# Three rows summed by one reduction into PSUM, outputs written from ScalarE, x1 transposed through one bank: the end of a Mamba and mixture-of-experts layer

## The chip, the cores and the metric

The kernel runs on one core of a Trainium2 chip. The metric is the device time of one execution in microseconds. Before the change, three runs took 1794.05, 1794.2 and 1795.5 us; the median is 1794.2 us.

## The reference

One layer over 4096 tokens of width 256. A Mamba block (a selective scan) is added to x and normalised to x1. Then each token goes to 6 of 32 experts and to one shared expert; the weighted sum is added to x1 and normalised again. What the changed part computes is the last lines of this:

```python
x = _layernorm(x + mamba(x))                       # x1
...
_, top_idx = jax.lax.top_k(corrected, TOP_K)       # TOP_K = 6
...
y = jnp.einsum('tei,ehi->teh', hmid, down_proj)
shared_out = silu(x @ shared_gate_w.T) * (x @ shared_up_w.T) @ shared_down_w.T
out = jnp.einsum('teh,te->th', y, combine) + shared_out
...
x = _layernorm(x + out)
```

## The kernel before

All numbers are f32 and every engine has its instruction stream written out by hand; semaphores order the engines, and an engine runs its own stream strictly in order. The Mamba block fills the first 1200 us or so. From there to 1662 us the experts run: 224 tiles of 128 rows that belong to one expert. Each tile's weighted results (128 rows of 256) are scattered by GpSimd to an array `results` in HBM, six rows side by side for each token. None of that is touched.

The part that is changed, called the end here, starts at 1662 us. It works on 8 chunks of 512 tokens (`NCH`), each of 4 tiles of 128 tokens (`TS`), so on 32 tiles (`NT`). Groups for the last normalisation are of 4 tiles as well (`GR`), so group g is chunk g. Two streams meet in `xall`, which holds x1 and becomes the output in place.

- The shared expert, by chunk c. TensorE transposes x1 (L1270, `transposed`), ScalarE copies the two halves out of PSUM (L1358), TensorE multiplies by gate and up weights (L1282), ScalarE takes the silu of the gates (L1365), VectorE multiplies by the ups (`product`, L1544), TensorE multiplies by the down weights (L1292), VectorE adds the 512 rows onto `xall` (`add_shared`, L1549). TensorE issues the transposes of chunk c+1 between the gate and up products of chunk c and its down products. The transposes use two banks of the PSUM tensor `px`, one for each half k of the width.
- The six expert rows of each token, by tile j. SyncE loads 128 x 6 x 256 numbers into one of 8 buffers (`gb`, a view of `wgu`; L1237), GpSimd adds rows 3 to 5 onto rows 0 to 2 (L1432, 768 numbers a partition) and then row 1 onto row 0 (L1435, 256). VectorE adds rows 0 and 2 onto `xall` (L1613, twice), and takes mean and variance (L1615, L1617).

After every fourth tile VectorE prepares mean and variance of the group (L1621, L1622), GpSimd raises the variance to the power -0.5 (`ln_rstd`, L1403, L1405), ScalarE scales the four tiles (`normalise`, L1385) and SyncE stores them (L1242).

The order on each engine is fixed by its loop. VectorE runs `product(c)` ahead of tile 4(c-1)+1, `add_shared(c)` ahead of tile 4(c-1)+3. GpSimd runs `ln_rstd(g)` behind its adds of tile 4(g+1)+2. ScalarE runs `shared(c)`, which holds the two silus of chunk c and the copies for chunk c+1, and `normalise(c-1)` behind it; so the silus of chunk c stand behind `normalise(c-2)`. SyncE issues all 32 loads, each of the last 24 after VectorE's adds on the tile 8 earlier, and only behind them the 8 stores.

Of the kernel before, what the change touches and what calls it, by code (L numbers as in the profile page):

```python
# [20 lines left out]
ALU = mybir.AluOpType  # L21
ACT = mybir.ActivationFunctionType
AX = mybir.AxisListType

P = 128
# [1025 lines left out]
def experts(nc, A, out, after):  # L1051
# [9 lines left out]
    with ExitStack() as ctx:  # L1061
# [3 lines left out]
        def sem(name):  # L1065
            return ctx.enter_context(nc.semaphore(name))
# [37 lines left out]
        gu_ps = ps[:, 0:4].rearrange("p (h a) n -> p h a n", h=HALVES)  # L1104
        dn_ps = ps[:, 4:6].rearrange("p a n -> p (a n)").rearrange("p (t d) -> p t d", d=D)

        tx_ps = px[:, :, 0:D]
        tg_ps, th_ps, td_ps = (ps[:, 2 * i:2 * i + 2, 0:(P if i == 1 else D)] for i in range(3))

# [26 lines left out]
        places_done = sem("places_done")  # L1136
        gathered = [sem(f"gathered{i}") for i in range(GB)]
        thirds = sem("thirds_added")
        halved = sem("halved")
        added = sem("added")  # L1140
        ln_step = sem("ln2_step")
        var_done = sem("var2_done")
# [48 lines left out]
        @block.sync  # L1191
        def _(sp):
            for dst, src in (
                (tile_no[:], A["tile_no"]),
                (beyond[:, NA:], A["tiles"].partition_broadcast(P)),
                (sgu[:], A["sguT"].rearrange("h (k p) n -> p h k n", p=P)),
                (sd[:], A["sdT"].rearrange("h p n -> p h n")),
            ):
                sp.dma_start(dst, src).then_inc(s_c, 16)

            for e in range(0, E, 4):
                sp.dma_start(wgu[:, e:e + 4], A["guT"][:, e:e + 4]).then_inc(s_w, 16)  # L1202
                sp.dma_start(wd[:, e:e + 4], A["dT"][:, e:e + 4]).then_inc(s_w, 16)  # L1203
            after.store_rows(sp, last_q, last_par)

            sp.wait_ge(tab_back, 1)
            for par in range(2):
                sp.wait_ge(after.scattered[par], 16 * TS * TOPK * (NCH - 2) // 2 + 16)

            first_rows = []  # L1210

            def step(i, r):

                if r == 0:
                    first_rows[:] = load_many(mybir.EngineType.SP, tab_row[0:1, 1, bass.ds(LAG + i, 8)], E * CAP - P)
                if valid(i, 0):

                    wait(sp, tx_full, i - XR + 1)

                    sp.sem_inc(after.seen, 1)  # L1220
                    wait(sp, places_done, i - XR + 1)
                    sp.dma_start(xg[:, r % XR, :], rows_d[bass.ds(first_rows[r], P), :]).then_inc(xg_landed[r % XR], 16)
                if isinstance(i, int) and i < NCH:
                    load_x(sp, i)

            def rest():
                sp.wait_ge(tab_back, 2)
                for par in range(2):
                    sp.wait_ge(after.scattered[par], 16 * TS * TOPK * NCH // 2 + 16)

            pipeline(sp, step, between=rest)
            for r in range(YR):
                sp.wait_ge(y_stored[r], 16 * (NTILE // YR))
            for j in range(NT):

                wait(sp, added, 2 * (j - GB + 1))
                sp.dma_start(gb[:, j % GB], res_d[j * P * TOPK:(j + 1) * P * TOPK].rearrange("(p k) d -> p k d", p=P)  # L1237
                             ).then_inc(gathered[j % GB], 16)
            o_d = out.rearrange("(j p) d -> p j d", p=P)
            for j in range(0, NT, GR):  # L1240
                sp.wait_ge(out_done, j + GR)
                sp.dma_start(o_d[:, j:j + GR, :], xall[:, j:j + GR, :]).then_inc(s_out, 16)  # L1242
            sp.wait_ge(s_out, 16 * (NT // GR))

        @block.tensor
        def _(pe):
# [16 lines left out]
            def transposed(c):  # L1263

                pe.wait_ge(s_x[c], 16)

                wait(pe, tr_done, KD * c)
                for k in range(KD):
                    for t in range(TS):
                        mm = pe.transpose(px[:, k, t * P:(t + 1) * P], xall[:, c * TS + t, k * P:(k + 1) * P], ident[:])  # L1270
                    mm.then_inc(tr_full, 1)

            def shared(c, another):
# [70 lines left out]
        @block.scalar  # L1344
        def _(act):
            for m in range(KI):
                after.scalar_task(act, ("GT", m), last_q, last_par, last_use(("GT", m)))
            after.scalar_task(act, ("NORM", 0), last_q, last_par, None)
            for m in range(KD):
                after.scalar_task(act, ("RX", m), last_q, last_par, last_use(("RX", m)))  # L1350
            after.scalar_task(act, ("PROB", 0), last_q, last_par, None)

            def copies(c):
                for k in range(KD):
                    act.wait_ge(tr_full, KD * c + k + 1)

                    wait(act, gu_full, 2 * HALVES * c)
                    act.activation(x1T[:, k, :], px[:, k, :], ACT.Copy).then_inc(tr_done, 1)  # L1358

            def shared(c, another):  # L1360
                for half in range(HALVES):
                    act.wait_ge(gu_full, 2 * (HALVES * c + half) + 1)

                    wait(act, dn_full, c)
                    act.activation(sg[:, half, :], gu_ps[:, half, 0, :], ACT.Silu).then_inc(sg_done, 1)  # L1365
                if another:
                    copies(c + 1)

            def step(i, r):
                if valid(i, 0):  # L1370
                    act.wait_ge(tx_full, i + 1)
                    wait(act, tg_full, i - 1)
                    act.activation(xgT[:, r % 2, :], tx_ps[:, r % 2, :], ACT.Copy).then_inc(xgT_done, 1)  # L1373
                if valid(i, 1):
                    q = (r + 1) % 2
                    act.wait_ge(tg_full, i)
                    wait(act, thm_done, i - 2)
                    act.activation(sg2[:, q, :], tg_ps[:, q, 0:EI], ACT.Silu).then_inc(tsg_done, 1)  # L1378

            pipeline(act, step)  # L1380

            def normalise(g):
                act.wait_ge(rstd_done, g + 1)
                for j in range(g * GR, (g + 1) * GR):
                    act.activation(xall[:, j, :], xall[:, j, :], ACT.Identity, bias=shift[:, j:j + 1],  # L1385
                                   scale=rstd[:, j:j + 1]).then_inc(out_done, 1)


            copies(0)
            done = 0  # L1390
            for g in range(NT // GR):
                while done < min(GR // TS * (g + 1) + 1, NCH):
                    shared(done, done + 1 < NCH)
                    done += 1
                normalise(g)

        @block.gpsimd
        def _(pool):
# [30 lines left out]
            for j in range(NT):  # L1429

                pool.wait_ge(gathered[j % GB], 16 * (j // GB + 1))
                pool.tensor_tensor(gb[:, j % GB, 0:TOPK // 2], gb[:, j % GB, 0:TOPK // 2], gb[:, j % GB, TOPK // 2:],  # L1432
                                   ALU.add).then_inc(thirds, 1)
                pool.wait_ge(thirds, j + 1)
                pool.tensor_tensor(gb[:, j % GB, 0], gb[:, j % GB, 0], gb[:, j % GB, 1], ALU.add).then_inc(halved, 1)  # L1435
                if j % GR == 2 and j > GR:
                    ln_rstd(j // GR - 1)
            ln_rstd(NT // GR - 1)

        @block.vector  # L1440
        def _(ve):
# [159 lines left out]
            for j in range(NT):  # L1601

                if j % TS == 1 and j // TS + 1 < NCH:
                    product(j // TS + 1)
                if j % TS == 3 and j // TS + 1 < NCH:
                    add_shared(j // TS + 1)
                if j % TS == 0:
                    ve.wait_ge(dn_added, j // TS + 1)
                ve.wait_ge(halved, j + 1)
                for k in (0, 2):  # L1610
                    if k > 0:
                        ve.wait_ge(added, 2 * j + 1)
                    ve.tensor_tensor(xall[:, j, :], xall[:, j, :], gb[:, j % GB, k, :], ALU.add).then_inc(added, 1)  # L1613
                ve.wait_ge(added, 2 * (j + 1))
                ve.bn_stats(stats[:, j, :], xall[:, j, :]).then_inc(ln_step, 1)  # L1615
                ve.wait_ge(ln_step, 2 * j + 1)
                ve.bn_aggr(mv[:, j, :], stats[:, j, :]).then_inc(ln_step, 1)  # L1617
                if j % GR == GR - 1:
                    g = slice(j + 1 - GR, j + 1)
                    ve.wait_ge(ln_step, 2 * j + 2)  # L1620
                    ve.tensor_scalar(minus[:, g], mv[:, g, 0], -1.0, None, ALU.mult)  # L1621
                    ve.tensor_scalar(var[:, g], mv[:, g, 1], LN_EPS, None, ALU.add).then_inc(var_done, 1)  # L1622
# [46 lines left out]
```

## Time and profile before

| | |
|---|---|
| median of the runs | 1794.2 us (1794.05 to 1795.5) |
| the profiled execution's own time | 1793.41 us |
| its span | 1791.6 us |
| TensorE busy over the span | 1260.3 us (70%) |
| VectorE busy | 1449.0 us (81%) |
| ScalarE busy | 864.4 us (48%) |
| GpSimd busy | 1160.1 us (65%) |
| the end: first transposes of x1 to the end of the span | 1662.1 to 1791.6 us |

The busy shares over the whole span say little here, as the change touches only the last 130 us. The engines are called PE (TensorE), PEld (TensorE's weight loads), DVE (VectorE), ACT (ScalarE), POOL (GpSimd) and SP (SyncE, whose queue is SPq) in the rows. A timeline row such as `1755.81 2.22 DVE L1613 ... x2` stands for two instructions that follow each other, 2.22 us from the start of the first to the end of the second.

### The profile page before, as it was taken

The numbers are of one execution on the slowest core, as the hardware profiler recorded it, in microseconds if no ns is written. First come the engines' busy times: TensorE is split into PE (matmuls) and PEld (weight loads), VectorE is DVE, ScalarE is ACT, GpSimd is POOL, SyncE is SP. The second block draws the span as 40 slices with busy tenths as digits, with TensorE's granted clock in tenths as the row PEclk, the third lists the DMA queues.
The fourth block names the chain that finished last, engine by engine and source line by source line (L and its number), as shares of the span: only waits on it lengthen the run. The fifth ranks groups of instructions, "written<-read, shape, count | busy, mean of one in ns | idle before, by whom it ended". The sixth has DMA issues, their size and how long they took to land. (4 is left out here: it accounts for less than half of the span.)

```text
span 1791.6 us, 25375 instructions
## 1 busy us (share of the span) xinstructions
PE 1260.3 (70%) x5848; PEld 900.1 (50%) x5911; DVE 1449.0 (81%) x2776; ACT 864.4 (48%) x1722; POOL 1160.1 (65%) x790
## 2 busy tenths in 40 slices
PE   6556576657648567567665665653899999999894
PEld 2334344434435434444443454542677777777552
DVE  3999999999999999999999998963555555555576
ACT  4756566465655555646646554411333333333222
POOL 0645656569749848847956976844576555555786
PEclk8777788789779689778878957755999999999997
DMA  8012002113103202302301310229665555555665
GB/s 274 35 36 83 1 32 70 30 44 123 53 24 110 87 4 98 117 1 73 117 30 32 123 52 19 71 87 410 206 197 182 162 167 167 165 162 161 251 230 192
DMA packets 103881, 200.53 MB, mean 112 GB/s; under 512 B 16497, under 2 KB 63729, under 8 KB 102769
## 3 DMA queue, kind: packets, MB, share of 16 engines
q1 hardware_dynamic: 82768, 133.42, 24.1%
q0 software_dynamic: 21024, 66.09, 9.9%
q8 instruction: 37, 0.61, 0.1%
q14 instruction: 52, 0.42, 0.1%
HBM read 124.74 MB, written 74.71 MB: 111 GB/s over the span
## 5 line engine op out<-in xcount | busy, mean ns | idle before, releaser
L895 POOL TENSOR_TENSOR dbu<-dtu,bb 128x1024 f32<-128x1024 f32 x256 | 603.4, 2358 | 303.4 <-DVE hc L983 298.9
L974 DVE TENSOR_TENSOR_SCAN h<-da_ps,carry,dbu 128x512 f32<-128x512 f32 x512 | 626.9, 1265 | 31.5 <-ACT da_ps L819 24.1
L819 ACT ACTIVATE da_ps<-dt,a_neg 128x512 f32<-128x512 f32 x512 | 348.9, 682 | 332.1 <-DVE h L974 330.2
L722 PE MATMUL y_ps<-identity,hc 128*128 128x128 f32 x2048 | 346.5, 326 | 122.7 <-DVE hc L983 121.9
L1425 POOL DMA_INDIRECT results<-g,place x224 | 214.5, 958 | 183.2 <-issue 102.6
L722 PEld LDWEIGHTS y_ps<-identity,hc 128*128 128x128 f32 x2048 | 311.0, 172 | 38.1 <-issue 23.6
L983 DVE TENSOR_TENSOR hc<-h,cb_ps 128x1024 f32<-128x1024 f32 x256 | 307.3, 1200 | 5.3 <-PE cb_ps L711 2.0
L711 PE MATMUL cb_ps<-bc,sel 128*128 128x512 bf16 x194 | 90.5, 466 | 295.9 <-DVE hc L983 295.8
L711 PEld LDWEIGHTS cb_ps<-bc,sel 128*128 128x128 bf16 x256 | 26.2, 102 | 516.7 <-DVE hc L983 503.3
L1318 PE MATMUL ps<-wgu,gT 128*128 x896 | 233.8, 384 | 0.8 <-DVE gT L1578 0.8
L410 POOL DMA_INDIRECT expert_rows<-x,rows_at x192 | 193.7, 1009 | 60.3 <-issue 40.8
L1373 ACT ACTIVATE gT<-px 128x256 f32<-128x256 f32 x224 | 85.8, 383 | 171.5 <-PE px L1309 169.9
L1578 DVE TENSOR_TENSOR gT<-xr,ps 128x128 f32<-128x128 f32 x224 | 64.5, 288 | 122.2 <-ACT xr L1378 120.5
L1318 PEld LDWEIGHTS ps<-wgu,gT 128*128 128x128 f32 x896 | 153.9, 192 | 13.6 <-issue 1.2
L1335 PE MATMUL ps<-wd,gT 128*128 x448 | 134.4, 382 | 0.0
L699 PE MATMUL px<-u,w_dt 128*128 128x512 f32 x256 | 122.8, 608 | 0.0
L1309 PE MATMUL px<-identity,xg 128*128 128x128 f32 x448 | 88.1, 279 | 42.2 <-issue 27.0
L1378 ACT ACTIVATE xr<-ps 128x128 f32<-128x128 f32 x224 | 62.1, 277 | 111.6 <-PE ps L1318 111.6
L1590 DVE TENSOR_SCALAR g<-ps,weight 128x256 f32<-128x256 f32 x224 | 106.3, 475 | 0.4 <-PE ps L1335 0.3
L1309 PEld LDWEIGHTS px<-identity,xg 128*128 128x128 f32 x448 | 60.6, 142 | 74.8 <-issue 38.8
L826 ACT ACTIVATE carry<-h 128x2 f32<-128x2 f32 x255 | 51.4, 201 | 94.5 <-DVE h L974 93.9
L1571 DVE TENSOR_TENSOR place<-xg,beyond 128x1 uint32 (+1 forms) x224 | 33.8, 151 | 64.0 <-issue 50.0
(197 smaller groups left out, 1790.3 us busy)
## 6 DMA issues: line engine op xcount, KB each, us to landing
xg<-expert_rows SPq DMA_DIRECT2D x224, 160.0 KB
bb<-b_rows SPq DMA_DIRECT2D x128, 256.0 KB, 3.3
wgu<-results SPq DMA_DIRECT2D x32, 768.0 KB, 4.4
wgu<-guT_d SPq DMA_DIRECT2D x8, 1024.0 KB, 23.1
expert_rows<-pads POOLq DMA_DIRECT2D x2, 2560.0 KB, 10.6
xT<-xT_d SPq DMA_DIRECT2D x8, 512.0 KB, 3.9
xr<-x_d SPq DMA_DIRECT2D x8, 512.0 KB, 5.0
x_rows<-x SPq DMA_DIRECT2D x8, 512.0 KB, 4.2
```

Source lines behind the costliest of these rows:

```text
L410: pool.indirect_dma_start(self.rows_d, bass.IndirectOffsetOnAxis(self.rows_at[:, qpar, t, k:k + 1], 0), self.x1[:, qpar, t, :], None).then ...
L699: mm = pe.matmul(out, lhsT, rhs, start=(k == 0), stop=(k == k1 - 1 and last))
L711: pe.matmul(cb_ps[:], sel[:, NST + n:NST + n + 1].to_broadcast([4 * BC, P]), bc3[:, par, :], start=True, stop=True).then_inc(cb_full, 1)
L722: mm = pe.matmul(y_ps[:, t, m * P:(m + 1) * P], hc[:, s % 2, m, t * P:(t + 1) * P], ident[:], is_transpose=True, start=(s % NST == 0 and m ...
L819: act.activation(da_ps[:, m, :], dt[:, par, mt, :], ACT.Exp, scale=a_neg[:, mt, n:n + 1]).then_inc(da_full, 1)
L895: pool.tensor_tensor(dbu[:, s % 2], dtu[:, MH * half:MH * (half + 1), :], bb[:, n, :].unsqueeze(1).to_broadcast([P, MH, CH]), ALU.mult).th ...
L974: ve.tensor_tensor_scan(h[:, s % HR, m, :], da_ps[:, m, :], dbu[:, s % 2, m, :], carry[:, n, m0 + m:m0 + m + 1], ALU.mult, ALU.add).then_i ...
L983: ve.tensor_tensor(hc[:, s % 2], h[:, s % HR], cb_ps[:].unsqueeze(1).to_broadcast([P, MH, CH]), ALU.mult).then_inc(hc_done, 1)
L1309: mm = pe.transpose(tx_ps[:, r % 2, k * P:(k + 1) * P], xg[:, r % XR, k * P:(k + 1) * P], ident[:])
L1318: mm = pe.matmul(tg_ps[:, q, :], xgT[:, q, k * P:(k + 1) * P], wgu[:, bass.ds(e, 1), k, :], start=(k == 0), stop=(k == KD - 1))
L1335: pe.matmul(td_ps[:, q, :], hT[:, q, :], wd[:, bass.ds(e, 1), :], start=True, stop=True).then_inc(td_full, 1)
L1425: pool.indirect_dma_start(res_d, bass.IndirectOffsetOnAxis(place[:, slot:slot + 1], 0), yb[:, slot, :], None).then_inc(y_stored[slot], 16)
```

## The change

The sum of three rows is now one instruction of VectorE, a tensor_reduce over the three, written to a bank of PSUM (`px[:, 1]`, two slots of 256 in turn); one addition puts it onto `xall`. GpSimd's second addition is gone. As the bank was one of the two of the transposes, both halves of x1 are now transposed through `px[:, 0]`, and the second half's transposes wait for ScalarE's copy of the first. `normalise` moves back on ScalarE: behind `shared(c)` stands `normalise(c-3)`, and the last three or four follow the last chunk. `ln_rstd(g)` on GpSimd stands one group later. The stores go from SyncE's queue to ScalarE's, one behind each `normalise`. The loads wait for the reduction (`third_sum`) of the tile 8 earlier.

```diff
+        row_sum = px[:, 1].rearrange("p (r d) -> p r d", d=D)
...
-                wait(sp, added, 2 * (j - GB + 1))
+                wait(sp, third_sum, j - GB + 1)
                 sp.dma_start(gb[:, j % GB], res_d[...]).then_inc(gathered[j % GB], 16)
-            o_d = out.rearrange("(j p) d -> p j d", p=P)
-            for j in range(0, NT, GR):
-                sp.wait_ge(out_done, j + GR)
-                sp.dma_start(o_d[:, j:j + GR, :], xall[:, j:j + GR, :]).then_inc(s_out, 16)
...
-                wait(pe, tr_done, KD * c)
                 for k in range(KD):
+                    wait(pe, tr_done, KD * c + k)
                     for t in range(TS):
-                        mm = pe.transpose(px[:, k, t * P:(t + 1) * P], xall[:, c * TS + t, k * P:(k + 1) * P], ident[:])
+                        mm = pe.transpose(px[:, 0, t * P:(t + 1) * P], xall[:, c * TS + t, k * P:(k + 1) * P], ident[:])
...
-                    act.activation(x1T[:, k, :], px[:, k, :], ACT.Copy).then_inc(tr_done, 1)
+                    act.activation(x1T[:, k, :], px[:, 0, :], ACT.Copy).then_inc(tr_done, 1)
...
+                act.wait_ge(out_done, GR * (g + 1))
+                act.dma_start(o_d[:, g * GR:(g + 1) * GR, :], xall[:, g * GR:(g + 1) * GR, :]).then_inc(s_out, 16)
...
-            done = 0
-            for g in range(NT // GR):
-                while done < min(GR // TS * (g + 1) + 1, NCH):
-                    shared(done, done + 1 < NCH)
-                    done += 1
+            for c in range(NCH):
+                shared(c, c + 1 < NCH)
+                if c - 3 >= 0:
+                    normalise(c - 3)
+            for g in range(NCH - 3, NT // GR):
                 normalise(g)
...
-                pool.wait_ge(thirds, j + 1)
-                pool.tensor_tensor(gb[:, j % GB, 0], gb[:, j % GB, 0], gb[:, j % GB, 1], ALU.add).then_inc(halved, 1)
-                if j % GR == 2 and j > GR:
-                    ln_rstd(j // GR - 1)
-            ln_rstd(NT // GR - 1)
+                if j % GR == 2 and j > 2 * GR:
+                    ln_rstd(j // GR - 2)
+            for g in range(NT // GR - 2, NT // GR):
+                ln_rstd(g)
...
-                ve.wait_ge(halved, j + 1)
-                for k in (0, 2):
-                    if k > 0:
-                        ve.wait_ge(added, 2 * j + 1)
-                    ve.tensor_tensor(xall[:, j, :], xall[:, j, :], gb[:, j % GB, k, :], ALU.add).then_inc(added, 1)
-                ve.wait_ge(added, 2 * (j + 1))
+                ve.wait_ge(thirds, j + 1)
+                ve.tensor_reduce(row_sum[:, j % 2, :], gb[:, j % GB, 0:TOPK // 2].rearrange("p k d -> p d k"), AX.X,
+                                 ALU.add).then_inc(third_sum, 1)
+                ve.wait_ge(third_sum, j + 1)
+                ve.tensor_tensor(xall[:, j, :], row_sum[:, j % 2, :], xall[:, j, :], ALU.add).then_inc(added, 1)
+                ve.wait_ge(added, j + 1)
                 ve.bn_stats(stats[:, j, :], xall[:, j, :]).then_inc(ln_step, 1)
```

ScalarE, the second to fourth chunk of the end, before: `sg` is a silu of the shared expert, `x1T` a copy of a transposed half, `xall` a tile normalised.

```order
L1365 ACTIVATE sg<-ps 128x512 [waits gu_full] x2
L1358 ACTIVATE x1T<-px 128x512 [waits gu_full,tr_full] x2
L1365 ACTIVATE sg<-ps 128x512 [waits dn_full,gu_full] x2
L1358 ACTIVATE x1T<-px 128x512 [waits gu_full,tr_full] x2
L1385 ACTIVATE xall<-xall,xr 128x256 [waits rstd2_done]
L1385 ACTIVATE xall<-xall,xr 128x256 x3
L1365 ACTIVATE sg<-ps 128x512 [waits dn_full,gu_full] x2
```

ScalarE from the same place, after (the line numbers are two lower there).

```order
L1363 ACTIVATE sg<-ps 128x512 [waits gu_full] x2
L1356 ACTIVATE x1T<-px 128x512 [waits gu_full,tr_full] x2
L1363 ACTIVATE sg<-ps 128x512 [waits dn_full,gu_full] x2
L1356 ACTIVATE x1T<-px 128x512 [waits gu_full,tr_full] x2
L1363 ACTIVATE sg<-ps 128x512 [waits dn_full,gu_full] x2
L1356 ACTIVATE x1T<-px 128x512 [waits gu_full,tr_full] x2
L1363 ACTIVATE sg<-ps 128x512 [waits dn_full,gu_full] x2
L1356 ACTIVATE x1T<-px 128x512 [waits gu_full,tr_full] x2
L1383 ACTIVATE xall<-xall,xr 128x256 [waits rstd2_done]
L1383 ACTIVATE xall<-xall,xr 128x256 x3
L1386 DMA out_d<-xall 128x4x256 [waits out_done]
L1363 ACTIVATE sg<-ps 128x512 [waits dn_full,gu_full] x2
```

The first normalisation stood in front of the silus of chunk 2; now it stands behind those of chunk 3, and a store follows it. TensorE, one chunk of the end, before: gate and up products (L1282), transposes of the next chunk (L1270), down products (L1292).

```order
L1282 MATMUL ps<-x1T,sgu 128x512 [waits hm_done]
L1282 MATMUL ps<-x1T,sgu 128x512 x3
L1270 MATMUL px<-identity,xall 128x128 [waits tr_done,x1_landed5]
L1270 MATMUL px<-identity,xall 128x128 x7
L1292 MATMUL ps<-sd,sg 128x256 [waits dn_added,hm_done]
L1292 MATMUL ps<-sd,sg 128x256 x7
```

TensorE at the same place, after.

```order
L1280 MATMUL ps<-x1T,sgu 128x512 [waits hm_done]
L1280 MATMUL ps<-x1T,sgu 128x512 x3
L1268 MATMUL px<-identity,xall 128x128 [waits tr_done,x1_landed5]
L1268 MATMUL px<-identity,xall 128x128 x3
L1268 MATMUL px<-identity,xall 128x128 [waits tr_done]
L1268 MATMUL px<-identity,xall 128x128 x3
L1290 MATMUL ps<-sd,sg 128x256 [waits dn_added,hm_done]
L1290 MATMUL ps<-sd,sg 128x256 x7
```

The eight transposes are now two groups of four with a wait for ScalarE's copy (`tr_done`) between them.

## Rows read from the trace of the kernel before

**Rows 1.** Who waited for whom, 1660 to 1792 us: waiter, awaited, us, times, longest.

```profile
ACT xall L1385 <- POOL xr L1405: 77.0, 8, 12.2
...
DVE sg L1544 <- ACT sg L1365: 15.9, 6, 2.7
```

**Rows 2.** Timeline, one chunk: start, duration, engine, line, operation, count, [idle before, releaser].

```profile
1752.34 1.28 DVE L1544 TENSOR_TENSOR sg<-sg,ps 128x512 f32<-128x512 f32 x2 [2.64 <-ACT sg L1365]
...
1753.54 1.68 DVE L1613 TENSOR_TENSOR xall<-xall,wgu 128x256 f32<-128x256 f32 x2
...
1754.90 1.99 POOL L1432 TENSOR_TENSOR wgu<-wgu 128x768 f32<-128x768 f32 x1
...
1755.81 2.22 DVE L1613 TENSOR_TENSOR xall<-xall,wgu 128x256 f32<-128x256 f32 x2
...
1758.63 1.19 DVE L1549 TENSOR_TENSOR xall<-xall,ps 128x1024 f32<-128x1024 f32 x1
...
1759.73 1.28 DVE L1613 TENSOR_TENSOR xall<-xall,wgu 128x256 f32<-128x256 f32 x2
...
1762.04 1.12 POOL L1403 TENSOR_TENSOR xr<-xr 128x4 f32<-128x4 f32 x1 [1.31 <-DVE xr L1622]
...
1763.48 2.07 ACT L1385 ACTIVATE xall<-xall,xr 128x256 f32<-128x256 f32 x4 [9.73 <-POOL xr L1405]
...
1766.06 1.28 DVE L1544 TENSOR_TENSOR sg<-sg,ps 128x512 f32<-128x512 f32 x2 [2.64 <-ACT sg L1365]
```

**Rows 3.** Groups by shape, 1660 to 1792 us: count, busy us, mean ns, idle before.

```profile
L1432 POOL TENSOR_TENSOR wgu<-wgu 128x768 f32<-128x768 f32 x32 | 60.6, 1893 | 5.7 <-DMA wgu<-results 5.7
...
L1435 POOL TENSOR_TENSOR wgu<-wgu 128x256 f32<-128x256 f32 x32 | 25.0, 780 | 2.5
```

**Rows 4.** Timeline, VectorE, the last tiles.

```profile
1781.49 0.85 DVE L1613 TENSOR_TENSOR xall<-xall,wgu 128x256 f32<-128x256 f32 x2
1782.38 0.43 DVE L1615 BATCH_NORM_STATS2 xr<-xall 128x6 f32<-128x256 f32 x1
...
1782.94 0.85 DVE L1613 TENSOR_TENSOR xall<-xall,wgu 128x256 f32<-128x256 f32 x2
```

**Rows 5.** Groups by shape of two of VectorE's reductions, whole span.

```profile
L518 DVE TENSOR_REDUCE msum<-chosen 128x32 f32<-128x128 f32 x8 | 3.0, 371 | 1.2 <-DVE rows_at L516 0.9
...
L478 DVE TENSOR_REDUCE rs<-prob 128x4 f32<-128x128 f32 x8 | 2.1, 262 | 0.5 <-ACT prob L379 0.5
```

**Rows 6.** Groups by shape, 1660 to 1792 us, VectorE with one operand in PSUM.

```profile
L1544 DVE TENSOR_TENSOR sg<-sg,ps 128x512 f32<-128x512 f32 x16 | 10.5, 684 | 27.0 <-ACT sg L1365 15.9 <-PE ps L1282 11.2
L1549 DVE TENSOR_TENSOR xall<-xall,ps 128x1024 f32<-128x1024 f32 x8 | 9.6, 1204 | 6.4 <-PE ps L1292 6.4
```

**Rows 7.** Timeline, the first two chunks of the end.

```profile
1662.81 1.08 ACT L1358 ACTIVATE x1T<-px 128x512 f32<-128x512 f32 x2 [3.22 <-PE px L1270]
...
1670.92 1.04 PE L1270 MATMUL px<-identity,xall 128*128 128x128 f32 x8
...
1671.56 1.09 ACT L1358 ACTIVATE x1T<-px 128x512 f32<-128x512 f32 x2 [1.56 <-PE px L1270]
1671.93 3.72 PE L1292 MATMUL ps<-sd,sg 128*128 128x256 f32 x16
...
1675.69 1.22 DVE L1549 TENSOR_TENSOR xall<-xall,ps 128x1024 f32<-128x1024 f32 x1 [3.81 <-PE ps L1292]
...
1682.63 0.69 DVE L1544 TENSOR_TENSOR sg<-sg,ps 128x512 f32<-128x512 f32 x1 [2.75 <-PE ps L1282]
1683.23 2.60 DVE L1613 TENSOR_TENSOR xall<-xall,wgu 128x256 f32<-128x256 f32 x2
```

**Rows 8.** Timeline, the last chunk's down products and the last statistics.

```profile
1767.40 6.78 PE L1292 MATMUL ps<-sd,sg 128*128 128x256 f32 x16 [3.14 <-DVE sg L1544]
...
1784.58 0.16 DVE L1622 TENSOR_SCALAR xr<-xr 128x4 f32<-128x4 f32 x1
```

**Rows 9.** Stretch after 1770 us: length, busy by engine, clock, DMA share, GB/s.

```profile
1770.00:1780.00 10.00, 4.18 (x11) 2.96 (x10) 7.82 (x17) 1.30 (x3) 6.71 (x7) 0.67 0.38 134
```

More of the change, by code:

```diff
@@ L1138, in experts @@
         thirds = sem("thirds_added")
-        halved = sem("halved")
+        third_sum = sem("third_summed")
         added = sem("added")
@@ L1386, in normalise @@
                                    scale=rstd[:, j:j + 1]).then_inc(out_done, 1)
+                act.wait_ge(out_done, GR * (g + 1))
+                act.dma_start(o_d[:, g * GR:(g + 1) * GR, :], xall[:, g * GR:(g + 1) * GR, :]).then_inc(s_out, 16)
+            o_d = out.rearrange("(j p) d -> p j d", p=P)
             copies(0)
-            done = 0
-            for g in range(NT // GR):
-                while done < min(GR // TS * (g + 1) + 1, NCH):
-                    shared(done, done + 1 < NCH)
-                    done += 1
+            for c in range(NCH):
[3 more added lines that the diff above has]
+            for g in range(NCH - 3, NT // GR):
                 normalise(g)
```

## The prediction, made before the changed kernel was run

> **What bounds the end now.** I read the table of waits of the last 130 us first, then the timeline of one chunk, then the groups by shape. The waits show a ring: ScalarE's normalisations wait 77.0 us for GpSimd, and VectorE's products wait 15.9 us for ScalarE's silus [rows 1]. The timeline shows it in order of time [rows 2]: VectorE has the variances of a group ready, for which GpSimd had waited 1.31 us, GpSimd starts L1403 at 1762.04 (1.12 us), ScalarE normalises from 1763.48 for 2.07 us, and behind that stand the silus for which VectorE's product had waited 2.64 us when it starts at 1766.06. One chunk takes 13.72 us, from product to product (1752.34 to 1766.06).
>
> VectorE's part of these 13.72 us: the two products take 1.20 from start to the next instruction's start (1752.34 to 1753.54), L1549 takes 1.10 (1758.63 to 1759.73), the two small instructions at a group's end about 0.27 (the last tile starts at 1782.94 and would be over after 1.45, as the one before it [rows 4]; L1622 ends at 1784.74 [rows 8], some 0.08 us of it overlapping what would follow). With the wait of 2.64 that leaves 8.5 us for four tiles, 2.13 us each.
>
> A tile undisturbed takes 1.45 us (1781.49 to 1782.94, rows 4): two additions 0.89, statistics 0.46, aggregate 0.10. It takes longer when GpSimd works: the pair of additions took 2.22 us while L1432 ran from 1754.90 to 1756.89 and L1435 behind it [rows 2], against 0.85 with GpSimd idle [rows 4]. So two things can be won: 2.64 us a chunk from the ring, and 0.68 us a tile from the disturbance.
>
> **What the change removes.** GpSimd's second addition goes: 32 times 780 ns, 25.0 us [rows 3]. GpSimd is not the bound by itself, so this shortens nothing directly. It now needs about 1.9 us a tile and has up to eight buffers of lead on VectorE, so VectorE doesn't wait for it, nor for the loads.
>
> The ring is opened. The silus of chunk c stand behind normalise(c-4) instead of normalise(c-2), as the order of ScalarE shows, and ln_rstd one group later on GpSimd: VectorE is more than four tiles, over 10 us, past the variances in question when it needs the silus. I take the whole 2.64 us a chunk as gone. What is late next is VectorE's own work, or TensorE.
>
> The disturbance goes as well: no instruction of VectorE's tile reads two operands from SBUF any more. The trace has L1549 and L1544, one operand in PSUM, at a mean of 1204 and 684 ns [rows 6], though GpSimd works beside them, as L1403 and the additions do in rows 2. [...]
>
> **What the reduction costs.** This is the term on which all rests, and the trace has no reduction of 768 numbers. It has two of 128 [rows 5]. L478 sums 32 neighbours into each of 4 results: 262 ns. L518 sums 4 numbers that lie 128 bytes apart into each of 32 results: 371 ns. The new one sums 3 numbers 1024 bytes apart into each of 256 results, so it is of L518's kind. VectorE's slope for numbers read in a row is 1.02 ns (L1549 less L1544, 520 ns for 512 [rows 6]). Three readings of the 109 ns between L518 and L478:
> - the distance costs: 1.02 + 109/128 = 1.87 ns a number, then 371 + 640 x 1.87 = 1.57 us;
> - the distance doubles the time of a number, 2.04 ns, and the fixed part is smaller: 371 + 640 x 2.04 = 1.68 us;
> - each result costs: 109/28 = 3.9 ns a result, then 262 + 640 x 1.02 + 252 x 3.9 = 1.90 us.
>
> The lower end, with no price for either, is 262 + 640 x 1.02 = 0.91 us. I take 1.70 us, as the middle one of the three, and keep 0.91 and 1.90 as ends. The Trainium skill has a sentence for each end. SBUF — State Buffer, in its note on cachelines ahead of the DMA setup-cost knee, says that an access that moves to another 16-byte line pays a penalty; L518 agrees. VectorE: DVE Perf Modes, the perf-mode tier table, gives tensor_reduce one element per cycle, from SBUF and PSUM alike, by which the reduction comes out at the lower end.
>
> **VectorE's tile after.** Reduction 1.70 + 0.03 to the addition that waits for it, then addition 0.46, statistics 0.46, aggregate 0.10 as above. The addition's one operand in PSUM costs nothing: L1549 and L1544 leave a fixed part of 164 ns, and 164 + 256 x 1.02 is 0.43, as now. Sum 2.75 us a tile, against 2.13 on average before. A chunk: 4 x 2.75 + 1.20 + 1.10 + 0.27 = 13.57 us, against 13.72. What the ring gives back, the longer tile takes.
>
> **The single bank.** The second half's transposes now wait for the first copy. At the start: first copy 1662.81 to 1663.35, the next four transposes reach ScalarE 0.64 us later (1670.92 to 1671.56 [rows 7]), the second copy ends at 1664.6 instead of 1663.9, so the gate products start 0.75 late. Around chunk 0's end: transposes at 1671.67, copy 1672.31 to 1672.85, second four issued until 1673.4, where L1292 stood at 1671.93: 1.46 us late. L1549 follows after 3.76, at 1677.15; the second product of chunk 1 after another 6.94 (1675.69 to 1682.63), at 1684.1; VectorE is at tile 1 at 1684.7 instead of 1683.23. VectorE waits for TensorE there before and after, so this 1.46 is on the path. From chunk 2 on TensorE needs 12.25 us a chunk (6.97 gate and up products, 1.72 transposes, 3.56 down products), under 13.57, and the price is hidden by VectorE; without that cover it would be 0.7 us a chunk.
>
> **The sum.** From 1684.7: 31 tiles x 2.75 = 85.3; six pairs of products 7.2; seven L1549 7.7; eight group ends 2.2; and a wait for the last down products. These took 6.8 us (1767.40 to 1774.21 [rows 8]) after an idle of 3.14 us, with the granted clock at a mean of 0.67 of the full 2.4 GHz in the stretch from 1770 [rows 9]; two tiles lie beside them, 5.5 us, which leaves 1.3. Together 103.7: VectorE ends at 1788.4 instead of 1784.74, 3.6 us later. What follows (GpSimd, ScalarE, the last store) is the same four tiles and one store, now from ScalarE's queue; I take 0, within 0.3 either way. The earlier stores share the DMA engines with loads that have a lead, so they cost nothing. The profiled execution of 1793.4 becomes 1797.0. The median of the runs is 0.8 above that execution: 1797.8 us.
>
> **The forecast and its rivals.**
> 1. The forecast: the reduction costs 1.57 to 1.90 us. With s for its time in us, the forecast moves by 31 us per us of s: 1.57 gives 1793.8, 1.90 gives 1804.0. This is the likeliest case, 72 in 100.
> 2. The reduction takes one element per cycle, 0.91 us, or little more. A tile is 1.96, a VectorE chunk 10.4, and TensorE becomes the bound with 12.25. Down products of chunk 7: gate products of chunk 1 start at 1676.95, plus 6 x 12.25 + 6.97 + 0.9 = 1758.3; L1549 at 1762.1, five tiles and a group end 11.2: 1773.3, 11.4 us earlier, 1782.8. A reduction of 1.3 us gives about 1785. For it: the rule by which this operation has one speed. Against it: L518's 109 ns. 20 in 100.
> 3. TensorE idles more often, between its two groups of transposes too, and its clock stays low in every chunk: down products take 6.8 us in every chunk (as in rows 8) where two tiles cover 5.5. VectorE waits 1.3 in six more chunks: 7.8 us, 1805.6. It decides once the down products take over 5.5 us. For it: an idle of 3.14 us before the last down products did this already [rows 8, 9]. Against it: VectorE's chunk is as long as before, so TensorE's idle is too. 6 in 100.
> 4. The ring isn't opened, since some wait keeps the silus behind a normalisation of the same lap. Then 2.64 stays in six chunks: plus 15.8, 1813.6. Against it: the order of ScalarE. 2 in 100.
>
> **How the numbers follow.** A measurement here can tell about 0.2% from no change, 3.6 us. My first case lies on that bound: of its 72, 36 fall within it, 34 above, 2 below. Case 2 is faster with its 20, cases 3 and 4 slower with 8. Faster 0.22, same 0.36, slower 0.42. The predicted time is 1797.8. The likeliest case's own range is 1793 to 1804; as the other sign holds a fifth, the range goes down to case 2: 1783 to 1804.
>
> **What would show it.** The reduction's mean, at 1.57 to 1.90 us, is the first row to look at; at 0.9 the forecast is wrong by case 2. The additions behind it at 0.43 us, whatever GpSimd does, show that the disturbance is gone; L1432 near 1.81 us too. The product's wait for ScalarE (L1544 before) should be gone, with VectorE busy nearly throughout from 1685 on. L1549 of chunk 0 near 1677.2 shows the price of the single bank. A wait of L1549 for TensorE in every chunk would be case 3.

## The result, and the profile after

The changed kernel takes 1784.03 us in the median of four runs (1783.78 to 1785.03), the kernel before 1794.85 in the four runs beside it (1794.05 to 1797.2). The ratio is 0.9939 (95% interval 0.9921 to 0.9956): 0.6% faster. The prediction was 1797.8 us with a range from 1783 to 1804, and 0.42 on slower, 0.36 on the same, 0.22 on faster. So 3.6 us slower than the 1794.2 us of before was forecast, and 10.8 us faster was measured. The time lies within the range only because the range was stretched down for the second case, and on the side that had the smallest chance.

The profiled execution has a span of 1783.2 us against 1791.6. The two traces don't reach the end at the same time: the first transposes of x1 start at 1662.12 before and at 1664.85 after, 2.7 us ahead of the changed part. That is chance: two more traces of the changed kernel, with instructions added only behind its end, have them at 1662.75 and 1664.33. So I compare lengths of the end, from there to VectorE's last statistics: 122.6 us before (1662.12 to 1784.74), 111.5 after (1664.85 to 1776.35), 11.1 us less. That agrees with the medians, 10.8 apart. What follows those statistics takes 6.9 us in both traces.

The waits of the end in the changed kernel (waiter, awaited, us, times, longest), to be held against [rows 1]:

```profile
ACT sg L1363 <- PE ps L1280: 48.9, 16, 4.6
POOL wgu L1433 <- DMA wgu<-results: 28.7, 15, 5.8
...
DVE sg L1545 <- PE ps L1280: 15.2, 8, 6.6
ACT xall L1383 <- POOL xr L1406: 13.3, 3, 6.5
...
DVE xall L1550 <- PE ps L1290: 6.4, 7, 4.5
...
PE px L1268 <- ACT x1T L1356: 5.5, 8, 0.7
```

ScalarE's 77.0 us of waiting for GpSimd are down to 13.3, and VectorE's waits for ScalarE are gone. Who waits for whom has turned round: VectorE's products wait for TensorE eight times (three before), VectorE's L1550 waits for TensorE in seven of eight chunks (four before), and TensorE waits for ScalarE's copy eight times. One chunk of the timeline, as in [rows 2]:

```profile
1704.15 1.22 DVE L1550 TENSOR_TENSOR xall<-xall,ps 128x1024 f32<-128x1024 f32 x1 [0.32 <-PE ps L1290]
...
1707.64 1.03 DVE L1612 TENSOR_REDUCE px<-wgu 128x256 f32<-128x768 f32 x1
1708.14 1.81 POOL L1433 TENSOR_TENSOR wgu<-wgu 128x768 f32<-128x768 f32 x1 [1.20 <-DMA wgu<-results]
1708.71 0.42 DVE L1615 TENSOR_TENSOR xall<-px,xall 128x256 f32<-128x256 f32 x1
...
1711.09 0.69 DVE L1545 TENSOR_TENSOR sg<-sg,ps 128x512 f32<-128x512 f32 x1 [0.69 <-PE ps L1280]
...
1712.11 0.65 PE L1268 MATMUL px<-identity,xall 128*128 128x128 f32 x4 [0.69 <-ACT x1T L1356]
1712.60 3.62 PE L1290 MATMUL ps<-sd,sg 128*128 128x256 f32 x16
...
1716.05 7.03 PE L1280 MATMUL ps<-x1T,sgu 128*128 128x512 f32 x16
1716.25 1.22 DVE L1550 TENSOR_TENSOR xall<-xall,ps 128x1024 f32<-128x1024 f32 x1 [0.32 <-PE ps L1290]
```

A chunk takes 12.10 us (1704.15 to 1716.25) instead of 13.72; this time from one chunk to the next is called a lap below. TensorE is the bound: gate and up products, four transposes, a wait of 0.69 for the copy, four transposes, down products. The groups by shape say why VectorE is not the bound (count, busy us, mean ns, idle before):

```profile
L1433 POOL TENSOR_TENSOR wgu<-wgu 128x768 f32<-128x768 f32 x32 | 57.9, 1814 | 29.4 <-DMA wgu<-results 28.7
...
L1290 PE MATMUL ps<-sd,sg 128*128 128x256 f32 x128 | 29.1, 380 | 0.9 <-DVE sg L1545 0.9
...
L1612 DVE TENSOR_REDUCE px<-wgu 128x256 f32<-128x768 f32 x32 | 32.9, 1028 | 0.0
```

The reduction takes 1.03 us, not 1.70. GpSimd's addition takes 1814 ns, no longer disturbed, against 1893 [rows 3].

### The profile page after: what moved, and what is told of

Read it like the earlier page. It is cut to its first block and busy times, and to the rows that moved or that the text cites. A ratio compares the mean times of both kernels' runs of the same rounds, so it can differ in the third digit from the quotient of the medians.

```text
span 1783.2 us, 25343 instructions
## 1 busy us (share of the span) xinstructions
PE 1254.5 (70%) x5848; PEld 894.6 (50%) x5911; DVE 1450.1 (81%) x2776; ACT 866.3 (49%) x1722; POOL 1132.4 (64%) x758
## 5 line engine op out<-in xcount | busy, mean ns | idle before, releaser
L1426 POOL DMA_INDIRECT results<-g,place x224 | 214.7, 959 | 183.3 <-issue 102.7
L1316 PEld LDWEIGHTS ps<-wgu,gT 128*128 128x128 f32 x896 | 154.2, 192 | 13.8 <-issue 1.3
```

What stands on the lines that cost most here:

```text
L1316: mm = pe.matmul(tg_ps[:, q, :], xgT[:, q, k * P:(k + 1) * P], wgu[:, bass.ds(e, 1), k, :], start=(k == 0), stop=(k == KD - 1))
L1426: pool.indirect_dma_start(res_d, bass.IndirectOffsetOnAxis(place[:, slot:slot + 1], 0), yb[:, slot, :], None).then_inc(y_stored[slot], 16)
```

## The experiments

Three questions: what the order brings and what the sum; whether the rest of the prediction's sum was right, with only the reduction mis-sized; and what a reduction costs. After them come variants that beat both kernels. Each was timed beside the kernel of before on the same chip, but not all on one chip. "The end" is the length from the first transposes of x1 to VectorE's last statistics in the profiled execution. It leaves out the part ahead, whose length differs by up to 3.2 us between these traces (the first transposes start between 1661.6 and 1664.9), so small differences between variants are read from it and not from the medians. In the diffs, "..." stands for code left out, and some lines are joined or told in short.

| kernel | median us | ratio to before, 95% | end us |
|---|---|---|---|
| before | 1794.2 to 1795.4 | | 122.6 |
| changed kernel | 1784.0 | 0.9939 (0.9921 to 0.9956) | 111.5 |
| order alone | 1785.8 | 0.9954 (0.9938 to 0.9971) | 111.9 |
| sum and single bank alone | 1789.7 | 0.9972 (0.9961 to 0.9983) | 116.8 |
| sum into SBUF, two banks | 1789.5 | 0.9976 (0.9965 to 0.9986) | 116.7 |
| two x1T buffers | 1782.0 | 0.9928 (0.9911 to 0.9944) | 109.9 |
| down products split | 1781.9 | 0.9929 (0.9912 to 0.9945) | 109.6 |
| ... and two additions in the tail | 1779.8 | 0.9916 (0.9900 to 0.9933) | 105.3 |
| ... and small instructions on GpSimd | 1775.1 | 0.9890 (0.9873 to 0.9906) | 102.7 |
| reduction over four rows | 1809.7 | 1.0085 (1.0068 to 1.0102) | 136.6 |

### The order alone

```diff
 (kernel before)
-            for g in range(NT // GR): ... shared(done) ...; normalise(g)
+            for c in range(NCH): shared(c); if c >= 3: normalise(c - 3)   # the rest behind
-                if j % GR == 2 and j > GR: ln_rstd(j // GR - 1)
+                if j % GR == 2 and j > 2 * GR: ln_rstd(j // GR - 2)
+                act.dma_start(o_d[...], xall[...])                        # stores from ScalarE
```

> The sums, the banks and GpSimd's two additions as before; only the order is the new one: normalise(c-3) behind shared(c) on ScalarE, ln_rstd one group later on GpSimd, stores from ScalarE. Theory A (the ring of waits was the bound of before, and opening it gives the gain): VectorE's wait for ScalarE, 2.64 us a chunk, is gone, the lap falls from 13.72 us to what the next bound asks. TensorE asks 11.44, GpSimd with both additions 4 x 2.75 + 1.3 = 12.3, so 12.3 a chunk and about 1785 us. Theory B (the gain comes from the cheap sum, and the order alone gives little since VectorE's tiles stay disturbed at 2.13 us or more): 1790 or more, VectorE without idle.

Measured: 1785.8 us, the end 111.9. That is theory A. Almost the whole gain is there without any reduction. Groups by shape of the end in this kernel:

```profile
L1431 POOL TENSOR_TENSOR wgu<-wgu 128x768 f32<-128x768 f32 x32 | 61.6, 1926 | 5.8 <-DMA wgu<-results 5.8
...
L1613 DVE TENSOR_TENSOR xall<-xall,wgu 128x256 f32<-128x256 f32 x64 | 51.1, 798 | 1.1
```

and two of VectorE's additions of the shared rows in its timeline, one lap apart:

```profile
1716.42 1.19 DVE L1549 TENSOR_TENSOR xall<-xall,ps 128x1024 f32<-128x1024 f32 x1
...
1728.84 1.19 DVE L1549 TENSOR_TENSOR xall<-xall,ps 128x1024 f32<-128x1024 f32 x1
```

The lap is 12.42 us, near the 12.3 expected from GpSimd's work. But that GpSimd is the bound is not shown. The stretch from 1700 to 1760 us (length, busy of TensorE, its weight loads, VectorE, ScalarE, GpSimd, clock, DMA share, GB/s):

```profile
1700.00:1760.00 60.00, 55.53 (x190) 32.94 (x188) 57.79 (x103) 19.81 (x38) 58.12 (x49) 1.00 0.85 285
```

GpSimd is busy 58.1 of 60 us and VectorE 57.8, and VectorE waits for nobody in this stretch: GpSimd is four to six tiles ahead of it. So the lap is VectorE's own work, with its additions held up by GpSimd's even more than before (798 ns against 736 in the kernel of before).

### The sum and the single bank alone

```diff
 (changed kernel, with the loops of before on ScalarE and GpSimd, stores from SyncE)
+            for g in range(NT // GR): ... shared(done) ...; normalise(g)
+                if j % GR == 2 and j > GR: ln_rstd(j // GR - 1)
```

> The new sum and the single bank with the order of before on ScalarE, GpSimd and SyncE. Theory A: the ring is still closed; its lap is product 1.2, L1549 1.1, 0.2, GpSimd and ScalarE 4.1, and three tiles, now of 2.07 us: 12.8 us against 13.72 before and 12.10 in the changed kernel. Six laps and 1.5 us lost at the start: 1789 to 1791 us. Theory B: the sum does it all, 1784 us, as the changed kernel.

Measured: 1789.7 us, the end 116.8, laps of 12.91. Theory A again. The ring is still there, only shorter:

```profile
ACT xall L1387 <- POOL xr L1407: 64.4, 8, 9.9
POOL xr L1405 <- DVE xr L1624: 41.8, 8, 9.1
...
DVE sg L1545 <- ACT sg L1367: 11.5, 6, 1.9
```

So the order brings 10.7 us of the end by itself, the sum 5.8 by itself, both together 11.1. They don't add up, since each leads to another bound: the ring 12.91, VectorE's additions beside a busy GpSimd 12.42, TensorE with one bank 12.10.

### What a reduction costs

```diff
 (changed kernel, behind the last statistics on VectorE)
+            red(so[:, 0:256], g3.rearrange("p k d -> p d k"))                      # 3 numbers 1024 bytes apart
+            red(so[:, 0:256], g768.rearrange("p (d k) -> p d k", k=3))             # 3 neighbours
+            ...                                                                    # 384, 4 apart, 4 neighbours, 32, 6 apart
```

> The changed kernel with 24 reductions more at the end of VectorE's stream, each shape three times, into an unused buffer. Measured is the duration of one. Theory A (the 109 ns of L518 over L478 are paid once per instruction): 256 results of 3 apart 1.03 us, 128 results of 3 apart 0.63, 32 of 4 apart 0.37, 256 results of 6 apart 1.81; which of the others pay it tells what for: 32 results of 4 neighbours 0.37 if it is the number of results, 0.26 if the distance; 4 results of 32 numbers 16 bytes apart the other way round. Theory B (the price is per number or per result, and something else made the reduction of the changed kernel cheap, as its output in PSUM): into SBUF 256 results of 3 apart take 1.57 to 1.90 us.

The answers for single instructions give the duration three times (minimum, median, maximum of one):

```profile
L1637 DVE TENSOR_REDUCE sg<-wgu x1: 1032/1032/1032, 1775.2 to 1775.2; 128x256 f32<-128x768 f32 x1
L1637 DVE TENSOR_REDUCE sg<-wgu x1: 953/953/953, 1777.4 to 1777.4; 128x256 f32<-128x768 f32 x1
...
L1637 DVE TENSOR_REDUCE sg<-wgu x1: 368/368/368, 1782.2 to 1782.2; 128x32 f32<-128x128 f32 x1
...
L1637 DVE TENSOR_REDUCE sg<-wgu x1: 286/286/286, 1783.4 to 1783.4; 128x32 f32<-128x128 f32 x1
...
L1637 DVE TENSOR_REDUCE sg<-wgu x1: 286/286/286, 1784.4 to 1784.4; 128x4 f32<-128x128 f32 x1
...
L1637 DVE TENSOR_REDUCE sg<-wgu x1: 2739/2739/2739, 1789.3 to 1789.3; 128x256 f32<-128x1536 f32 x1
```

In this order: 3 apart, 3 neighbours, 4 at 128 bytes (the shape of L518), 4 neighbours, 32 neighbours, 6 at 1024 bytes. The number of results costs nothing (286 for 32 results and for 4). The output in PSUM has no part in it (1032 into SBUF, 1028 into PSUM). But theory A fell as well: neighbours cost (953 - 286)/640 = 1.04 ns a number, and 6 apart should then take 1.75 us and took 2.74, so a distance does cost per number, 0.64 ns there and (368 - 286)/128 = 0.64 in L518's shape, but (1032 - 953)/768 = 0.10 with three. A second series told apart what makes the three cheap.

```diff
+            for k in (2, 3, 4, 5, 6):
+                red(so[:, 0:128], flat[:, 0:k, 0:128].rearrange("p k d -> p d k"))  # 1024 bytes apart
+            ...                                                                     # 128 and 2048 bytes apart, 24 at 16 bytes
```

> The changed kernel with 28 more reductions at the end of VectorE's stream, each shape twice. Measured are the durations. From the first such run: neighbours cost 1.04 ns a number and a fixed 0.15 us, a distance adds 0.64 ns a number where 4, 6 or 32 numbers make a result, 0.10 where 3 do. Theory A (it depends on how many numbers make a result): 2 and 3 rows of 128 take 0.42 and 0.59 us, 4, 5 and 6 rows 1.01, 1.22 and 1.44, whether the rows lie 1024, 2048 or 128 bytes apart. Theory B (it depends on the distance or on where rows lie): 3 numbers at 2048 bytes, or 24 numbers at 16 bytes, come out on the other side.

```profile
L1636 DVE TENSOR_REDUCE sg<-wgu x1: 423/423/423, 1776.3 to 1776.3; 128x128 f32<-128x256 f32 x1
L1636 DVE TENSOR_REDUCE sg<-wgu x1: 593/593/593, 1776.7 to 1776.7; 128x128 f32<-128x384 f32 x1
...
L1636 DVE TENSOR_REDUCE sg<-wgu x1: 1021/1021/1021, 1779.1 to 1779.1; 128x128 f32<-128x512 f32 x1
L1636 DVE TENSOR_REDUCE sg<-wgu x1: 1232/1232/1232, 1780.1 to 1780.1; 128x128 f32<-128x640 f32 x1
...
L1636 DVE TENSOR_REDUCE sg<-wgu x1: 1446/1446/1446, 1782.6 to 1782.6; 128x128 f32<-128x768 f32 x1
...
L1636 DVE TENSOR_REDUCE sg<-wgu x1: 592/592/592, 1790.1 to 1790.1; 128x128 f32<-128x384 f32 x1
L1636 DVE TENSOR_REDUCE sg<-wgu x1: 1018/1018/1018, 1790.7 to 1790.7; 128x128 f32<-128x512 f32 x1
...
L1636 DVE TENSOR_REDUCE sg<-wgu x1: 686/686/686, 1793.5 to 1793.5; 128x128 f32<-128x512 f32 x1
```

The first five are 2, 3, 4, 5 and 6 numbers 1024 bytes apart into 128 results. The step from 3 to 4 is 0.43 us, the others 0.17 and 0.21. Then 3 and 4 numbers at 2048 bytes: the same as at 1024; the last, 4 neighbours, 0.69. At 128 bytes it went the same way (261, 368, 421 ns for 3, 4, 5 into 32 results), and at 16 bytes, where only many numbers per result were tried, they are dear too (375 ns for 32 numbers into each of 4 results, 286 as neighbours). Theory A of this run holds: what counts is whether a result takes up to three numbers or four and more. Why that is so no run here shows.

### The reduction at the predicted size

```diff
-                ve.tensor_reduce(row_sum[:, j % 2, :], gb[:, j % GB, 0:TOPK // 2]...
+                ve.tensor_reduce(row_sum[:, j % 2, :], gb[:, j % GB, 0:4]...
```

> The changed kernel with a reduction over four rows instead of three (row 3, already added once, is counted again, so the output differs): 1024 numbers, and by the run on reductions a distance costs 0.64 us per 1000 numbers more from four on, so 1.79 us instead of 1.03. This puts the reduction where the prediction had it. If the rest of the prediction's sum holds, with 31 us per us of reduction: 1797.8 + 2.8 = 1800.6 us, VectorE's lap 13.9, no waits for TensorE in the laps. If something else in the sum was wrong too, the time is elsewhere, by as much.

This kernel's output is not the layer's, as row 3 is counted twice; only its time is of use. Measured: 1809.7 us, where 1800.6 was expected, and 14.3 over the kernel before beside it; the end is 136.6 us, 13.9 longer. In this kernel the reduction took more than expected, and another instruction did too (groups by shape, VectorE):

```profile
L1612 DVE TENSOR_REDUCE px<-wgu 128x256 f32<-128x1024 f32 x32 | 61.4, 1919 | 0.0
...
L1623 DVE TENSOR_SCALAR xr<-xr 128x4 f32<-128x4 f32 x8 | 6.1, 758 | 0.3
```

With 1.92 us the prediction's sum has VectorE end 3.6 + 31 x 0.22 = 10.4 us later than before (1804.6 us in its own terms). L1623, the minus of the means, takes 8 x 0.59 = 4.7 us over its usual 0.17. The sum's wait of 1.3 us for the last down products did not occur, as the longer tiles cover them. 10.4 + 4.7 - 1.3 is 13.8, against 13.9 measured. So the rest of the sum holds but for these two terms, and L1623 is the one that I had not thought disturbable. VectorE's wait for TensorE was gone from the laps, as the sum had it.

The clock of the prediction's third case shows here as well. In three chunks TensorE idled 2.1 to 3.4 us ahead of the down products, and they took 5.41 us instead of 3.62 to 3.72:

```profile
1731.43 5.41 PE L1290 MATMUL ps<-sd,sg 128*128 128x256 f32 x16 [3.42 <-DVE sg L1545]
```

The granted clock was 0.68 of the full one in these 5.41 us. VectorE did not wait, since two tiles of 2.97 us lie beside the products.

### The single bank

Sum into SBUF, two banks for the transposes:

```diff
-        row_sum = px[:, 1]...
+        row_sum = wgu[:]...[:, GB * TOPK * D:GB * TOPK * D + 2 * D]...
-                        mm = pe.transpose(px[:, 0, ...
+                        mm = pe.transpose(px[:, k, ...
```

> The changed kernel with the reduction written to SBUF and both banks given back to the transposes. If the single bank costs its 0.65 us a chunk on TensorE (lap 12.10) and the addition, now with two operands in SBUF, is not held up by GpSimd: lap 11.45, 1779.5 us. If the addition is held up while L1433 (1.81 us) runs, as the additions of before were, by 0.4 us a tile on average: VectorE's lap 10.9 + 1.6 = 12.5, 1785 to 1788 us.

Measured: 1789.5 us, the end 116.7, worse than with the single bank. The addition had two operands in SBUF again and was held up (timeline, GpSimd and VectorE):

```profile
1730.30 1.80 POOL L1433 TENSOR_TENSOR wgu<-wgu 128x768 f32<-128x768 f32 x1 [3.01 <-DMA wgu<-results]
1730.44 1.95 DVE L1615 TENSOR_TENSOR xall<-wgu,xall 128x256 f32<-128x256 f32 x1
```

1.95 us for an addition of 0.43: it starts in GpSimd's 1.80 and ends behind it. Its mean was 800 ns, 0.37 us a tile over the undisturbed one, as expected. The time is above the 1785 to 1788 expected; L1623, held up here too (455 ns on average), is a part of that. The place of the sum in PSUM is worth more than the bank costs.

The other way is to keep PSUM for the sum and make TensorE's order hide the copy. Two x1T buffers, so that the copies needn't wait for the chunk's products:

```diff
+        x1Ts = [x1T, x1T2]
                     for half: gate and up products with x1Ts[c % 2]
+                    if another: transposed(c + 1, (half,))
```

> The changed kernel with two x1T buffers in turn; the transposes of the next chunk's first half stand between the two halves of the gate and up products, those of the second half behind them, each copied at once. TensorE then doesn't wait for a copy: lap 11.44 instead of 12.10 us, seven laps, 1779.5 us. If TensorE is not the bound of the changed kernel, 1784.

Measured: 1782.0 us, the end 109.9, a lap of 11.88 instead of the expected 11.44. The wait for the copy went, but the first half's transposes had also covered TensorE's wait for the second product; in their new place they don't:

```profile
1719.23 0.60 PE L1271 MATMUL px<-identity,xall 128*128 128x128 f32 x4
1719.50 0.69 DVE L1548 TENSOR_TENSOR sg<-sg,ps 128x512 f32<-128x512 f32 x1 [0.89 <-PE ps L1283]
...
1720.24 3.72 PE L1293 MATMUL ps<-sd,sg 128*128 128x256 f32 x16 [0.41 <-DVE sg L1548]
```

So the down products were split instead, with one x1T buffer:

```diff
+                if another: transposed(c + 1, (0,))
+                pe.wait_ge(hm_done, HALVES * c + 1)      # first product only
+                for t in (0, 2): down(t, 0)
+                if another: transposed(c + 1, (1,))
+                pe.wait_ge(hm_done, HALVES * (c + 1))
+                for t in (0, 2): down(t, 1)
+                for t in (1, 3): down(t, 0), down(t, 1)
```

> The changed kernel, single bank kept, with another order on TensorE: behind the gate and up products come the transposes of the first half, then the down products of tiles 0 and 2 with the first half of sg (4 matmuls a group, 0.87 us), which need only VectorE's first product, then the transposes of the second half, then the rest. The wait for ScalarE's copy, 0.69 us, is covered and so is the wait for the second product. If TensorE with the single bank is the bound of the changed kernel (lap 12.10): lap 11.44, seven laps, 4.6 us less, 1779.5 us. If VectorE or the loads are: 1784.

Measured: 1781.9 us, the end 109.6, where 1779.5 was expected. One lap was 11.30 (the best), the others from 11.5 to 12.3. TensorE was no longer the bound in them. What VectorE did in the longest lap:

```profile
1727.52 1.81 POOL L1442 TENSOR_TENSOR wgu<-wgu 128x768 f32<-128x768 f32 x1 [1.03 <-DMA wgu<-results]
1727.74 1.62 DVE L1632 TENSOR_SCALAR xr<-xr 128x4 f32<-128x4 f32 x1
1729.27 0.15 DVE L1633 TENSOR_SCALAR xr<-xr 128x4 f32<-128x4 f32 x1
```

The minus of four means, 0.17 us by itself, took 1.62 and ended when GpSimd's addition did. This is the instruction that was too long with four rows as well.

### Two more steps

For the last five tiles GpSimd, which has time, makes its second addition and VectorE the two of before:

```diff
+                if j >= NT - 5: pool.tensor_tensor(gb[0], gb[0], gb[1], ALU.add)         # GpSimd
+                if j >= NT - 5: xall += gb[0]; xall += gb[2]                             # VectorE, else the reduction
```

> As the run before, and for the last five tiles the sums as in the kernel of before: GpSimd adds row 1 onto row 0, VectorE makes two additions from SBUF. GpSimd has the time (it waits 28.7 us for loads in the changed kernel) and is done before VectorE comes there, so these additions are undisturbed: 1.45 us a tile instead of 2.07. 3.1 us less than the run before, 1776.5 us. If GpSimd comes late or disturbs them, no gain: 1779.5.

Measured: 1779.8 us, the end 105.3. From the last addition of the shared rows to the last statistics it is 9.0 us (1760.42 to 1769.43), where the run before had 12.1 (1760.29 to 1772.38): the 3.1 us expected. The medians are 2.1 us apart. The 1776.5 us expected was missed by the 2.4 us that the run before it had missed already, and by this 1.0.

Then minus and variance go to GpSimd:

```diff
 def ln_rstd(g):
+                pool.wait_ge(ln_step, 2 * GR * (g + 1))
+                pool.tensor_scalar(minus[:, r], mv[:, r, 0], -1.0, None, ALU.mult)
+                pool.tensor_scalar(var[:, r], mv[:, r, 1], LN_EPS, None, ALU.add).then_inc(var_done, 1)
```

> The kernel with the split down products and the two-addition tail, and the two small instructions at a group's end (minus and variance, 128x4) moved from VectorE to GpSimd, ahead of its power. In that kernel the first of them took 0.70 us on average and up to 1.47, against 0.17 when GpSimd is idle. If it was held up by GpSimd's addition and made VectorE the bound of the laps (11.3 to 12.1): laps of 11.44 or less throughout, VectorE again with a wait for TensorE, 2.5 us less, 1777 us. If the laps are set by something else: 1779.8 as before the move, or more, as GpSimd's small instructions cost it 0.3 us a group.

Measured: 1775.1 us (1774.92 to 1775.89), the end 102.7. The median is 4.7 less than that of the run before it, but the trace shows only part of this as the move's. From the first L1567 to the last, seven laps take 79.5 us instead of 82.0, which is the 2.5 expected. The end is 2.6 shorter, some 0.3 of it only because its last two instructions are no longer VectorE's. The rest lies ahead of the end or in the scatter between runs, and the runs don't tell them apart. The laps are equal now:

```profile
1711.55 1.19 DVE L1567 TENSOR_TENSOR xall<-xall,ps 128x1024 f32<-128x1024 f32 x1
...
1722.85 1.19 DVE L1567 TENSOR_TENSOR xall<-xall,ps 128x1024 f32<-128x1024 f32 x1
```

and the stretch from 1700 to 1740 us (length, busy of TensorE, its weight loads, VectorE, ScalarE, GpSimd, clock, DMA share, GB/s) has TensorE without a gap:

```profile
1700.00:1740.00 40.00, 40.00 (x136) 23.00 (x135) 36.70 (x69) 14.25 (x26) 29.56 (x27) 1.00 0.92 308
```

This is the fastest kernel of the study: 1.1% faster than before, 8.9 us under the changed kernel by the medians.

## Why the prediction was wrong

**The ring of waits** was right: its wait of 2.64 us a chunk is gone, and the run with the order alone shows that this is the larger part of the gain: 10.7 of the end's 11.1 us come without the new sum.

**The disturbance** was right for the tile: the addition with one operand in PSUM takes 0.42 us beside GpSimd's addition, and in SBUF it took 0.80 on average. It was wrong for the two small instructions at a group's end, which I put at 0.27 us a group. I had counted only instructions with two operands in SBUF; the first of the two has one, and is held up too once GpSimd's long addition falls on it. In the changed kernel this costs little (L1623 2.2 us in sum, 276 ns on average), as VectorE has slack. The Trainium skill (SBUF — State Buffer, Who interferes with whom) names tensor_scalar among the operations that can take the pair of ports that VectorE shares with GpSimd; the 1.62 us of L1632 agree.

**The cost of the reduction is the step that failed.** I wrote 1.70 us, from a reduction of 4 numbers into each result, and priced distance by number. It measured 1.03. With 1.70 VectorE was to be the bound at 13.57 us a chunk; with 1.03 TensorE is, at 12.10. The reading of L518 was right in kind for L518, and too high: a distance costs 0.64 ns a number (I had 0.85 to 1.02). But the class was wrong, as reductions of up to three numbers pay only 0.10. I treated "sums few numbers that lie apart" as one kind. With the right size the prediction's own sum of case 2 holds: it gave 1782.8 us for 0.91 and about 1785 for 1.3; measured 1784.0 for 1.03. The Trainium skill has a penalty for each access to another 16-byte line (SBUF — State Buffer, the note on cachelines); the reductions of four and more show it, those of three hardly, though each of their numbers, 128 to 2048 bytes apart, lies in another line than the one before it. Its rule of one element per cycle (VectorE: DVE Perf Modes, perf-mode tier table) goes with the prediction's 0.91 us, 0.12 under what three rows cost. Here the measurement decides: either rule holds for one of two classes.

**The tile** at 2.75 us was wrong by about the same 0.67: it is 2.06 (1771.87 to 1773.93, one reduction to the next). The other three terms of the tile were right.

**The single bank** was right: L1550 of chunk 0 starts 15.10 us after the first transposes, where I had 15.03. I called its price hidden behind VectorE from chunk 2 on; with the cheap reduction that cover is gone, and the wait of 0.69 us for the copy stands in every lap of 12.10, the 0.7 us a chunk of the prediction. With the down products split and the small instructions moved the laps are 11.30.

**The clock** as a rival fell: the down products have a mean of 380 ns against 445 before, and the granted clock stays at its full level, 1.00, from 1700 to 1760 us, where before it was 0.96. At a reduction of 1.92 us the clock did fall in three chunks (the run with four rows), and cost nothing there.

**The loads** were said to have a lead. GpSimd in fact waits 28.7 us for them, 15 times, and they still cost nothing, as VectorE never waits for GpSimd's sum.

**The chances** were the second fault. The sum had a slope of 31 us for each us of one unmeasured operation, and the nearest row was of another shape. 72 in 100 on the upper readings was too much for one row.

## What to carry to other kernels

Ask of each term how much of the time hangs on it, and where one unmeasured operation carries it all, leave both sides nearly open: a row of a like operation with another inner length can be of another class. When a ring of waits is opened and a cheaper operation is put in at the same time, the gains don't add; each leads to its own next bound, here 12.91, 12.42 and 12.10 us a lap. Once the big instructions are out of each other's way, look at the smallest ones: four numbers took 1.62 us on VectorE beside a long addition of GpSimd, and moving them took 2.5 us off seven laps.

## What the runs showed of the hardware that I had not expected

- A tensor_reduce in f32 costs 1.04 ns a number for neighbours (953 ns for 768, 286 for 128), whatever the number of results. Where the numbers of a result lie 128 to 2048 bytes apart, up to three per result add 0.10 ns a number or less and four or more add 0.64: 128 results of 3 take 0.59 us, of 4 1.02 us.
- A tensor_scalar on 128x4 numbers in SBUF took up to 1.62 us beside GpSimd's 1.81 us addition (the run with the down products split), 0.17 without it.
- The tensor_reduce was not held up by that addition at all: 1.00 to 1.04 us with GpSimd working or idle, while additions with two operands in SBUF took up to 2.07 us (the run with the sum in SBUF).
